# Two edge layers with plain float32 products in place of three split ones, and ScalarE scaling the last two of ten bases

**Profile.** One profiled execution on the slowest core, in us unless ns is written; L12 is line 12 of the kernel. 1 busy time (PEld: TensorE's weight loads), 2 busy tenths in 40 slices (PEclk: granted clock), 3 DMA queues, 4 the chain that ended last, 5 costly groups with the idle time before them and its releaser, 6 DMA issues. The chain is left out here.

```text
span 4843.1 us, 68519 instructions
## 1 busy us (share of the span) xinstructions
PE 3662.8 (76%) x17046; PEld 2838.1 (59%) x17046; DVE 3004.1 (62%) x9010; ACT 1679.2 (35%) x4054; POOL 2105.5 (43%) x1984
## 2 busy tenths in 40 slices
PE   4563598887787849999699995999622536689985
PEld 1332466665676638888578884777411325568874
DVE  6796586665776647777566664788644435545553
ACT  0121073333776812221111110455444013345553
POOL 0685145554775435554233232777477544400000
PEclk5787599999887979999899998999855669899995
DMA  7101044444664332222211112766355656610019
GB/s 296 46 2 5 17 139 132 128 130 120 193 183 124 96 94 66 66 66 62 69 35 37 35 37 83 235 223 221 104 164 164 214 164 183 182 26 0 0 32 288
DMA packets 425740, 540.46 MB, mean 112 GB/s; under 512 B 72747, under 2 KB 367734, under 8 KB 425468
## 3 DMA queue, kind: packets, MB, share of 16 engines
q1 hardware_dynamic: 346077, 323.17, 20.7%
q0 software_dynamic: 79520, 215.56, 16.6%
HBM read 322.82 MB, written 215.73 MB: 111 GB/s over the span
## 5 line engine op out<-in xcount | busy, mean ns | idle before, releaser
L1722 DVE SCALAR_TENSOR_TENSOR l2e_M<-psum,coef,l2e_M 128x256 f32<-128x256 f32 x1332 | 582.4, 479 | 291.6 <-PE psum L1624 264.7
L1624 PE MATMUL psum<-l2e_Bhigh,l2e_gThigh 128*128 128x512 f32 x1480 | 581.8, 393 | 2.5 <-DVE l2e_M L1722 2.5
L1624 PE MATMUL psum<-l2e_Blow,l2e_gThigh 128*128 128x512 f32 x1480 | 578.5, 391 | 0.0
L1624 PE MATMUL psum<-l2e_Bhigh,l2e_gTlow 128*128 128x512 f32 x1480 | 577.8, 390 | 0.0
L1585 POOL TENSOR_TENSOR l2e_Mlow<-l2e_M,l2e_Mhigh 128x512 fp32r<-128x512 f32 x74 | 95.7, 1293 | 621.3 <-ACT l2e_Mhigh L1673 621.3
L1656 ACT ACTIVATE l2e_gThigh<-psum 128x512 fp32r<-128x512 f32 x74 | 44.3, 599 | 903.2 <-PE psum L1600 903.2
L1048 PE MATMUL psum<-l_W,l_aggT 128*128 128x256 f32 x1184 | 324.8, 397 | 0.0
L1624 PEld LDWEIGHTS psum<-l2e_Bhigh,l2e_gThigh 128*128 128x128 f32 x1480 | 279.4, 189 | 58.9 <-DVE l2e_M L1722 2.9
L1624 PEld LDWEIGHTS psum<-l2e_Bhigh,l2e_gTlow 128*128 128x128 f32 x1480 | 279.0, 189 | 58.7
L1624 PEld LDWEIGHTS psum<-l2e_Blow,l2e_gThigh 128*128 128x128 f32 x1480 | 279.4, 189 | 55.8
L915 POOL DMA_INDIRECT l_G<-sums,sorted_rec x222 | 240.0, 1081 | 142.9 <-PE psum L1035 95.1
(11 more groups left out here) (441 smaller groups left out, 9683.7 us busy)
## 6 DMA issues: line engine op xcount, KB each, us to landing
sums<-R SPq DMA_DIRECT2D x148, 256.0 KB
node_sums<-zero SPq DMA_DIRECT2D x1, 18944.0 KB
dense_sums<-zero SPq DMA_DIRECT2D x1, 18944.0 KB
na_X<-in_x SPq DMA_DIRECT2D x37, 512.0 KB, 5.0
x<-na_X SPq DMA_DIRECT2D x37, 512.0 KB, 3.7
node_sums<-l2e_res SPq DMA_DIRECT2D x74, 256.0 KB, 2.1
nd_X<-x SPq DMA_DIRECT2D x37, 512.0 KB, 3.5
x<-nd_X SPq DMA_DIRECT2D x37, 512.0 KB, 3.2
```

What stands on the lines that cost most here:

```text
L1624: ins = nc.tensor.matmul(C.bank[1 + (i + 2 * par) % 4][:, :], gT[x][:, par, 2 * j + h, :], B[y][:, h, 2 * p:2 * p + 2, :].rearrange("p b d ...
L1722: ins = nc.vector.scalar_tensor_tensor(out=out, in0=bank, scalar=c, in1=out, op0=ALU.mult, op1=ALU.add)
```

**Starting point.**

| | us |
|---|---|
| median of 3 runs (lowest to highest) | 4846.68 (4844.78 to 4849.33) |
| the profiled execution: its own time / its span | 4844.58 / 4843.1 |
| TensorE busy over the span | 3662.8 (76%) |
| VectorE busy | 3004.1 (62%) |
| GpSimd busy | 2105.5 (43%) |
| ScalarE busy | 1679.2 (35%) |
| projections of both layers (line 1624), first to last start | 1785.6 to 2972.6 |
| one weighing on VectorE (line 1722), mean | 0.479 |
| VectorE's low part of the transposed rows (lines 1697 and 1699), mean | 0.68 |
| GpSimd's low part of the message (line 1585), mean | 1.293 |
| the four transposes of a step (line 1600), start to the next product's start | 0.35 |

**Task.**

```python
def _rgcn_layer(h, basis, comp, loop_w, bias, src, dst, etypes, enorm):
    hsrc = h[src]
    coef = comp[etypes]
    msg = jnp.zeros_like(hsrc)
    for b in range(basis.shape[0]):
        msg = msg + coef[:, b:b + 1] * (hsrc @ basis[b])
    msg = msg * enorm
    agg = jax.ops.segment_sum(msg, dst, num_segments=h.shape[0])
    return agg + bias + h @ loop_w
```

**Change tried.** The bases, the loop weights, the transposed rows, the message and the 0/1 matrix become plain float32 tiles, and each group of three split products becomes one plain product. The load and the split ahead of each layer become a load inside the layer's own block. VectorE weighs the first eight bases; the last pair is scaled by ScalarE out of PSUM into a tile Y, and the sum by destination takes three operands a chunk (M and the two halves of Y). The sum follows the projections by one step where it followed by two.

```diff
@@ -1511,24 +1511,17 @@
     table, flat = sums[:, layer, :], sums.rearrange("e k d -> (e k) d")
     with ExitStack() as ctx:
         m = Mem(nc, ctx)
-        B = [m.sb(f"{tag}_B{part}", [P, 2, NB, D], F32R) for part in ("high", "low")]
-        L = [m.sb(f"{tag}_L{part}", [P, 2, D], F32R) for part in ("high", "low")] if head else None
-        with ExitStack() as load:
-            raw = Mem(nc, load).sb(f"{tag}_raw", [P, 2, NB, D])
-            rawL = Mem(nc, load).sb(f"{tag}_rawL", [P, 2, D])
-            load_all(nc, C, tag, [(raw[:, h, :, :], A[f"l2_basis{layer}"][:, h * P:(h + 1) * P, :].rearrange("b p d -> p b d")) for h in range(2)] +
-                     ([(rawL[:, :, :], A["l2_lw1"].rearrange("(h p) d -> p h d", p=P))] if head else []))
-            split_in_two(nc, Mem(nc, load), f"{tag}_B", [(raw[:, h, :, :], B[0][:, h, :, :], B[1][:, h, :, :]) for h in range(2)] +
-                         ([(rawL[:, :, :], L[0][:, :, :], L[1][:, :, :])] if head else []))
+        B = m.sb(f"{tag}_B", [P, 2, NB, D])
+        L = m.sb(f"{tag}_L", [P, 2, D]) if head else None
         GR = 2 if head else 4
         G = m.sb(f"{tag}_G", [P, GR, KC, D])
-        gT = [m.sb(f"{tag}_gT{part}", [P, 2, KC * 2, P], F32R) for part in ("high", "low")]
+        gT = m.sb(f"{tag}_gT", [P, 2, KC * 2, P])
         M = m.sb(f"{tag}_M", [P, 2, KC, D])
-        Mp = [m.sb(f"{tag}_M{part}", [P, 2, KC, D], F32R) for part in ("high", "low")]
-        seg = m.sb(f"{tag}_seg", [P, 2, KC, P], F32R)
+        Y = m.sb(f"{tag}_Y", [P, 2, KC, 2, D])
+        seg = m.sb(f"{tag}_seg", [P, 2, KC, P])
         res = m.sb(f"{tag}_res", [P, 2, KC, D])
-        joined, turned, highs, lows, projected, weighed, mhigh, mlow, segged, summed, evac = (
-            m.sem(f"{tag}_{x}") for x in ("joined", "turned", "highs", "lows", "projected", "weighed", "mhigh", "mlow", "segged", "summed", "evac"))
+        loaded, joined, turned, kept, projected, weighed, taken, segged, summed, evac = (
+            m.sem(f"{tag}_{x}") for x in ("loaded", "joined", "turned", "kept", "projected", "weighed", "taken", "segged", "summed", "evac"))
         got = [C.mem.sem(f"{tag}_got{j}") for j in range(GR)]
         stored = [m.sem(f"{tag}_stored{j}") for j in range(2)]
         if head:
@@ -1541,6 +1534,8 @@
             attr_got = [C.mem.sem(f"attr_got{j}") for j in range(2)]
             attr_put = [m.sem(f"attr_put{j}") for j in range(2)]
         PAIRS = NB // 2
+        LAST = PAIRS - 1
+        WEIGHED = KC * 2 * LAST
 
         def rows_at(s):
             return XS[:, bass.ds(s * KC, KC), :]
@@ -1579,14 +1574,10 @@
                     out = rows_at(s) if head else G[:, par, :, :]
                     nc.gpsimd.tensor_tensor(out, rows_at(s), G[:, par, :, :], ALU.add).then_inc(joined, 1)
 
-                def low(s, r):
-                    par = r % 2
-                    pool.wait_ge(mhigh, s + 1)
-                    nc.gpsimd.tensor_tensor(Mp[1][:, par, :, :], M[:, par, :, :], Mp[0][:, par, :, :], ALU.subtract).then_inc(mlow, 1)
                 if head:
-                    walk(n, [(0, gather), (1, join), (4, fetch), (7, low), (7, gather_attr)], 4)
+                    walk(n, [(0, gather), (1, join), (4, fetch), (7, gather_attr)], 4)
                 else:
-                    walk(n, [(0, gather), (1, join), (4, low)], 4)
+                    walk(n, [(0, gather), (1, join)], 4)
 
             @block.tensor
             def _(pe):
@@ -1594,7 +1585,7 @@
                     par = r % 2
                     pe.wait_ge(normed if head else joined, s + 1)
                     if not first(s, 1):
-                        pe.wait_ge(lows, s)
+                        pe.wait_ge(kept, s)
                     for q in range(2 * KC):
                         x = Z[:, par, q // 2, (q % 2) * P:(q % 2 + 1) * P] if head else G[:, r, q // 2, (q % 2) * P:(q % 2 + 1) * P]
                         ins = nc.tensor.transpose(C.bank[0][:, q * P:(q + 1) * P], x, C.ident[:, :])
@@ -1602,42 +1593,46 @@
 
                 def loop(s, r):
                     par = r % 2
-                    pe.wait_ge(lows, s + 1)
+                    pe.wait_ge(kept, s + 1)
                     if not first(s, 1):
                         pe.wait_ge(loop_kept, s)
                     for j in range(KC):
-                        for k, (h, x, y) in enumerate(PART_PRODUCTS):
-                            ins = nc.tensor.matmul(C.bank[7][:, j * D:(j + 1) * D], gT[x][:, par, 2 * j + h, :], L[y][:, h, :],
-                                                   start=k == 0, stop=k == len(PART_PRODUCTS) - 1)
+                        for h in range(2):
+                            ins = nc.tensor.matmul(C.bank[7][:, j * D:(j + 1) * D], gT[:, par, 2 * j + h, :], L[:, h, :], start=h == 0, stop=h == 1)
                     ins.then_inc(looped, 1)
 
                 def project(s, r):
                     par = r % 2
-                    pe.wait_ge(lows, s + 1)
+                    pe.wait_ge(kept, s + 1)
                     for p in range(PAIRS):
                         for j in range(KC):
 
                             i = p * KC + j
-                            if not (first(s, 1) and p < 2):
-                                pe.wait_ge(weighed, s * (KC * NB) + (2 * KC * (p - 2) + KC + j + 1))
-                            for k, (h, x, y) in enumerate(PART_PRODUCTS):
-                                ins = nc.tensor.matmul(C.bank[1 + (i + 2 * par) % 4][:, :], gT[x][:, par, 2 * j + h, :],
-                                                       B[y][:, h, 2 * p:2 * p + 2, :].rearrange("p b d -> p (b d)"),
-                                                       start=k == 0, stop=k == len(PART_PRODUCTS) - 1)
+                            if p >= 2:
+                                pe.wait_ge(weighed, s * WEIGHED + (2 * KC * (p - 2) + KC + j + 1))
+                            elif p == 1 and not first(s, 1):
+                                pe.wait_ge(taken, s * (2 * KC) + (2 * j + 2 - 2 * KC))
+                            elif not first(s, 1):
+                                pe.wait_ge(weighed, s * WEIGHED + (KC + j + 1 - 2 * KC))
+                            for h in range(2):
+                                ins = nc.tensor.matmul(C.bank[1 + (i + 2 * par) % 4][:, :], gT[:, par, 2 * j + h, :],
+                                                       B[:, h, 2 * p:2 * p + 2, :].rearrange("p b d -> p (b d)"), start=h == 0, stop=h == 1)
                             ins.then_inc(projected, 1)
 
                 def total(s, r):
                     par = r % 2
                     pe.wait_ge(segged, s + 1)
-                    pe.wait_ge(mlow, s + 1)
+                    pe.wait_ge(weighed, s * WEIGHED + WEIGHED)
+                    pe.wait_ge(taken, s * (2 * KC) + 2 * KC)
                     if not first(s, 2):
                         pe.wait_ge(evac, s + (-1))
                     for j in range(KC):
-                        for x in range(2):
-                            ins = nc.tensor.matmul(C.bank[5 + par][:, j * D:(j + 1) * D], seg[:, par, j, :], Mp[x][:, par, j, :],
-                                                   start=x == 0, stop=x == 1)
+                        parts = (M[:, par, j, :], Y[:, par, j, 0, :], Y[:, par, j, 1, :])
+                        for x, part in enumerate(parts):
+                            ins = nc.tensor.matmul(C.bank[5 + par][:, j * D:(j + 1) * D], seg[:, par, j, :], part, start=x == 0, stop=x == 2)
                     ins.then_inc(summed, 1)
-                run_steps(pe, n, [(0, turn)] + ([(1, loop)] if head else []) + [(1, project), (3, total)], 4)
+                pe.wait_ge(loaded, 16 * (3 if head else 2))
+                run_steps(pe, n, [(0, turn)] + ([(1, loop)] if head else []) + [(1, project), (2, total)], 4)
 
             @block.scalar
             def _(act):
@@ -1653,7 +1648,7 @@
                         act.wait_ge(projected, s * (KC * PAIRS) + (-KC * PAIRS))
                         if head:
                             act.wait_ge(looped, s + (-1))
-                    nc.scalar.activation(gT[0][:, par, :, :].rearrange("p q e -> p (q e)"), C.bank[0][:, :], ACT.Copy if head else ACT.Relu).then_inc(highs, 1)
+                    nc.scalar.activation(gT[:, par, :, :].rearrange("p q e -> p (q e)"), C.bank[0][:, :], ACT.Copy if head else ACT.Relu).then_inc(kept, 1)
 
                 def keep_loop(s, par):
                     act.wait_ge(looped, s + 1)
@@ -1666,15 +1661,21 @@
                         ins = nc.scalar.activation(seg[:, par, j, :], C.same_d[:, bass.ds((s * KC + j) * P, P)], ACT.Copy)
                     ins.then_inc(segged, 1)
 
-                def high(s, par):
-                    act.wait_ge(weighed, s * (KC * NB) + KC * NB)
+                def take(s, par):
                     if not first(s, 2):
                         act.wait_ge(summed, s + (-1))
```

(38 more changed lines are left out.)

**Predicted.** TensorE was taken to bound both layers; shorter steps save 37 x 4.0 + 37 x 3.6 = 281 us and layer starts 38 us, about 319 us together, giving 4528 us, 8 times in 10 between 4490 and 4590 us.

**After the run.** Run time went up by 7.9%.

The changed kernel takes 5225.42 us (median of 4 runs, 5224.42 to 5229.44), the kernel before 4845.73 us (4 runs, 4841.04 to 4849.33). The ratio is 1.0786, with a 95% interval of 1.0767 to 1.0804: slower by 380 us. The profiled execution of the changed kernel took 5224.99 us and spans 5223.4 us.

The account below looks back on a forecast made before the run.

Parts of the forecast that it names:

- The bound: Both edge layers: TensorE sets the step, busy 594.65 and 543.00 of 600 us in the windows before the change.
- The step that failed: Projections: a plain float32 product costs 0.453 us for 512 columns, so a step's projections fall from 13.6 to 9.1 us.
- The small stalls: Steps of both layers: stalls lift the floors of 11.7 and 10.9 us to 12.0 and 11.0 us.
- the floor of layer two: TensorE's step in layer two without stalls, claimed to become 10.9 us.
- The schedule and the other engines: Steps of layer one: VectorE falls from 11.4 to about 8.8 us, under TensorE; GpSimd loses 1.3 us a step.
- The start of the layers: Ahead of each layer: without the split the load covers the first gathers, saving some 19 us per layer, 38 in all.
- The strongest way to the other side: Plain 512-column products at 0.9 us: steps of some 21 us, kernel about 5210 us; slower given 0.05.

**Why the prediction was wrong.**

**The bound was right.** The forecast held that TensorE alone sets the step in both layers. In the changed kernel it is busy for 700.00 of 700.00 us in layer one and for 660.00 of 660.00 us inside layer two, at a granted clock of 1.00, and it waited 2.2 us in all for a weighed bank.

**The step that failed: "Plain float32 so costs twice as much per column, about 0.453 us for 512, and two plain products replace six split ones."** The forecast read this off an earlier stage, where plain float32 instructions of 256 columns start every 0.226 us, and took an instruction for a product. A plain product is two instructions. The page of the kernel before showed it in the count of that very stage:

```profile
L1133 PE MATMUL psum<-na_W,na_yT 128*128 128x256 f32 x592 | 179.2, 469 | 40.1 <-ACT na_yT L1234 40.0
```

That stage runs 37 steps, each with four tiles and two halves of the weights: 8 products, 296 in all, and the row counts 592. One of its steps in TensorE's timeline of the kernel before:

```profile
1300.72 3.72 PE L1133 MATMUL psum<-na_W,na_yT 128*128 128x256 f32 x16
1304.27 1.04 PE L1125 MATMUL psum<-ident,na_Y 128*128 128x128 f32 x8
```

Eight products take 3.55 us, 0.44 us each at 256 columns, so some 0.89 us at 512. The changed kernel measured 0.86 us, with 2960 instructions for its 1480 projection products. Three split products, 3 x 0.227 = 0.68 us, are cheaper than one plain product. The Trainium skill, page "Perfetto Trace Analysis", section "Engine Utilization", gives TensorE an output rate of 307.2 G elements a second, halved for FP32_LOW_HIGH; an estimate from that is 0.427 us for 128 x 512 outputs. The trace agrees for one instruction (0.429 us) and not for a product (0.86 us), so read as the price of a plain product it would have led to the same miss.

**What the miss was worth.** In the changed kernel the projections took 17.17 us a step where 9.1 were forecast, the sum 2.59 where 1.36 were, and layer one's loop product 1.73 where 0.91 were: (8.1 + 1.2) x 74 + 0.8 x 37 = 718 us, against 697 us between the forecast of 4528 us and the measured 5225.42 us. The small stalls that were added (0.3 and 0.1 us a step) did not come, which takes back some 15 us. Two slips are small: the floor of layer two adds up to 10.8 us and not 10.9 by the forecast's own terms, and the transposes, put at 0.35 us a step, took 0.43 us.

**The schedule and the other engines were right, and a run shows it.** With the schedule of the change but two float32r products in the place of each plain one, which is just the forecast price, and with the low parts left out, the kernel took 4541.06 us. So that VectorE, ScalarE and GpSimd would keep pace held; VectorE was busy for 296.55 of 400 us there, 8.8 us a step, as forecast. That run also rounds the bases after loading them, which delays the first transpose by 7 us in layer one and 3 us in layer two against the change.

**The start of the layers** was forecast to gain 38 us, because the bases are no longer split ahead of the layer and their load can run beside the first gathers. From the scatter that ends the stage before to the first transpose, layer one's start fell from 39.8 to 22.6 us and layer two's from 35.1 to 21.8 us: 30.5 us. The forecast took layer one's 31.1 us from the load to the first transpose for both layers; in layer two it had been 26.0 us.

**The strongest way to the other side** was named: a plain 512-column product at 0.9 us, because it costs four split ones or because the clock halves, and a time of 5210 us. The first of the two is what happened, at 3.8 split ones; the granted clock stayed at 1.00. That the time is only 15 us off is in part luck: 0.9 us instead of 0.86 puts the projections some 60 us too high, and the sum and the loop product, for which this way named no price, took some 120 us more than forecast. Slower was given a chance of 5%, and the counts in the rows, which show the two instructions at 256 columns already, stand in none of the forecast's terms.

**The main cause of the outcome** is thus the price of a plain float32 product on TensorE: two instructions, each 1.9 times as long at 512 columns as the one of a float32r product. The change replaces 60 float32r instructions of 0.227 us a step by 40 plain ones of 0.429 us, and 4 of 0.12 us in the sum by 12 of 0.215 us. In layer two, with 0.43 us of transposes, that makes 14.5 us a step before and 20.2 us after; 14.52 and 20.26 us were measured. With the products alone put back as split ones the kernel took 5002.65 us and its layers shrank by 238 us; with the end of the step alone put back (weighing of all ten bases, split message, sum of two float32r products) it took 5088.23 us and its layers shrank by 146 us. The two add to 384 us; the layers had grown by 383 us. The work taken off VectorE and GpSimd was worth nothing: in the kernel before, TensorE had waited 5.4 us for VectorE's weighing in both layers together. How the 146 us divide between the type of the sum's operands and their number, three a chunk because ScalarE's tile has two halves, was not run. An estimate from the prices above: six float32r products would take 0.7 us, and two plain ones, of M alone, 0.9 us, against 0.47 us before and 2.59 us after, so most of the 2.12 us takes both.

**What to carry to other kernels.**

Price a product by the number of its instructions times the distance between their starts, and check the number of instructions in the row against the number of products in the code: a factor of two can hide there while every duration looks right. Where TensorE bounds the stage, three float32r products of split operands (0.68 us at 512 columns) beat one plain float32 product (0.86 us), and adding partial results by further plain products is dear. When a forecast has one price under nearly all its terms, the rival that doubles that price deserves the check that tells the two apart.

**What the runs showed of the hardware.**

- A plain float32 product of 512 columns is two instructions starting 0.429 us apart, 256 columns two of 0.215 us: time goes with the columns. A float32r product is one, at 0.227 and 0.12 us. Per column a plain product so costs 3.8 and 3.6 times a float32r one.
- A float32 transpose is a single instruction: four of 128 columns take 0.43 us in the changed kernel, 0.107 us each, the price per column of one of the two instructions of a plain product.
- Where a float32r product follows a plain instruction, the distance between two starts is not the price of the first. With the projections alone put back as split products, four transposes stood 0.35 us ahead of the first float32r product and that one 0.20 us ahead of the next; with the sum alone put back, the first float32r product stood 0.52 us ahead of the next, and the plain projections ahead of it spanned 16.77 us instead of 17.17. Summed over the change of type, the distances are those of the prices again.
- The granted clock was 1.00 from 1800 to 2200 us, inside layer one, with either kind of product, so the higher price of a plain one is not a matter of the clock.
